# A macaron transformer layer: an earlier start of the small loads, squares on two engines, and an output stored slice by slice

## The chip, the cores and the metric

The kernel runs on all 8 cores of one Trainium2 chip. Each core computes one of the 8 sequences of the batch (2048 tokens, 1024 features) with no exchange between cores. The metric is device microseconds of the slowest core.

## What is computed

```python
x = x + 0.5 * ffn(layernorm(x))
x = x + attn(layernorm(x))          # 16 heads of 64, LoRA of rank 8 on qkv and on the projection
x = x + 0.5 * ffn(layernorm(x))     # the same ffn and the same weights

def ffn(x):
    gf = global_net(x.mean(axis=1))               # three small layers, once per sequence
    out = x
    for _ in range(3):
        tf = coupling_net(out)                    # 1024 -> 1024 -> 512 -> 256 -> 1, gelu
        c = 0.1 + adaptive_range * (0.7*gf + 0.3*tf - 0.5) * 2
        out = out + c * twist(out)
    return out
```

The softmax of the attention is `softmax(q @ k.T / 8)`.

## The kernel before

The whole of x stays in SBUF for the length of the kernel, features on the 128 partitions, as `xr`: 8 chunks of 128 features by 2048 tokens in float32. The host hands x over transposed, as `xT`, and takes `y` in the same layout. A small scheduler class, `Sched`, collects the instructions of each engine in program order and puts waits on semaphores where the code asks for them (`S.wait`); `S.dma_batch` makes an engine wait until every DMA that was issued so far on a semaphore has landed. Every DMA from SyncE counts on the one semaphore `hw`, those from GpSimd on `sw` and `sw2`; `te`, `ac`, `ve` and `gp` count the compute engines.

**The start.** SyncE issues the 8 loads of `xr` (line 347, 1 MB each). GpSimd loads the weights of the feed-forward net from the start (line 354). `load_bias_cols` (line 359) then loads the biases of that net through SyncE, one column of 128 values per DMA, 8 for `b1s`, 4 for `b2s`, 2 for `b3s`, 4 for `gb1s` and 2 for `gb2s`, and begins each of these five groups with `S.dma_batch("sync", "hw")`. Three DMAs of one value each into `sc8` end this chain (lines 391 to 395). VectorE scales two of these values (lines 417 and 419) before anything else of its work on x, and then begins the first layer norm.

**The layer norm**, `emit_ln` (line 422): for each chunk VectorE casts x to bfloat16 (line 430), ScalarE squares it (line 433), and TensorE sums both over the partitions with a column of ones (lines 439 and 442). Two buffers of each kind alternate. VectorE and ScalarE wait once for all of x (`x_loaded`, lines 780 and 781).

**The feed-forward net**, `emit_ffn` (line 558): 8 slices of 256 tokens, two in flight, three cycles each. `emit_tail` ends a cycle; in the third it adds half of the result into the slice's columns of `xr` (line 724).

**The bounds**, lines 1045 to 1102, stand between the q and k projections and the attention. The norms of q and k bound the softmax: for each of 8 chunks of `Qs`, then of `Ks`, ScalarE squares 128x2048 values into `qsq` (line 1053), and TensorE sums the squares by head (line 1062). ScalarE waits for these matmuls before it squares the next chunk into the same buffer. Into every second chunk `emit_wbuild` (line 1014) is woven: it adds the LoRA product to a block of the projection's weights, 8 matmuls (line 1027) and 8 operations of VectorE (line 1032), which read the block `wpf` that SyncE loaded (line 1005, 512 KB) and write `wstage`. GpSimd stores `wstage` to HBM as `wph` (line 1039). SyncE loads the next `wpf` when a block is built; VectorE waits for the store of `wstage` to land before it writes the next. So 16 chunks carry 8 builds. A maximum over the tokens (line 1070) ends the q half and the k half.

**The end.** When the last tail is done, SyncE stores `y` from `xr` with 8 DMAs of 1 MB (line 1331).

Of the kernel before, what the change touches and what calls it, by code (L numbers as in the profile page):

```python
# [6 lines left out]
BF16 = mybir.dt.bfloat16  # L7
AF = mybir.ActivationFunctionType
ALU = mybir.AluOpType
# [121 lines left out]
def build_program(T=2048):  # L131
    CH = 8
    D = CH * 128
    SL = T // 8
# [39 lines left out]
    M = Mem(nc)  # L174
# [51 lines left out]
    ao = A0  # L226
    def alloA(name, shape, dtype):
        nonlocal ao
        t = M.at(name, shape, dtype, ao)
        ao += ((int(np.prod(shape[1:])) * mybir.dt.size(dtype) + 31) // 32) * 32  # L230
        return t
# [3 lines left out]
    PT1 = alloA("PT1", [128, 2 * QBL], BF16)  # L235
    lrow0 = alloA("lrow0", [1, 2 * QBL], F32)
    lrow1 = alloA("lrow1", [1, 2 * QBL], F32)
    araw0 = alloA("araw0", [64, 2 * QBL], BF16)
    araw1 = alloA("araw1", [64, 2 * QBL], BF16)
    qsq = M.at("qsq", [128, T], BF16, A0)  # L240
    assert ao <= A0 + CH * T * bf16b

    co = C0
# [92 lines left out]
    S = Sched(nc)  # L336
# [5 lines left out]
                act_func_set_id=NLE_IDX, ins=[], outs=[])))  # L342
    for s in ("hw", "sw", "sw2", "te", "ac", "ve", "gp"):
        S.sem(s)

    for c in range(CH):
        S.op("sync", lambda e, c=c: e.dma_start(
            xr[:, c * T:(c + 1) * T], xT[c * 128:(c + 1) * 128, :]),
            inc="hw", n=16)
    x_loaded = S.tok("hw")  # L350

    def load_w_chunks(dst, src, ncols, nch, tag):
        for c in range(nch):
# [65 lines left out]
    S.op("vector", lambda e: e.tensor_scalar_mul(sc(SC_GB3H), sc(SC_MB), 0.5),  # L419
         inc="ve", reads=("sc8",), writes=("sc8",))  # L420

    def emit_ln(want_gc):
        prev_mm = []
        for c in range(CH):
            xb = xbf if c % 2 == 0 else xbf2
            xq = xsq if c % 2 == 0 else xsq2
            if c >= 2:
                S.wait("vector", prev_mm[c - 2])
                S.wait("scalar", prev_mm[c - 2])
            S.op("vector", lambda e, c=c, xb=xb: e.tensor_copy(  # L430
                xb[:], xr[:, c * T:(c + 1) * T]), inc="ve",
                writes=(xb.name,))
            S.op("scalar", lambda e, c=c, xq=xq: e.activation(
                xq[:], xr[:, c * T:(c + 1) * T], AF.Square), inc="ac",
                writes=(xq.name,))
            S.wait("tensor", S.tok("ve"))
            S.wait("tensor", S.tok("ac"))
            for (o, n) in nslices(T):
                S.op("tensor", lambda e, c=c, o=o, n=n, xb=xb: e.matmul(  # L439
                    PS[0:1, o:o + n], onesc_b[:], xb[:, o:o + n],  # L440
                    start=(c == 0), stop=(c == CH - 1)))
                S.op("tensor", lambda e, c=c, o=o, n=n, xq=xq: e.matmul(
                    PS[0:1, 2048 + o:2048 + o + n], onesc_b[:], xq[:, o:o + n],
                    start=(c == 0), stop=(c == CH - 1)))
            prev_mm.append(S.close("tensor", "te"))
        sums_tok = S.tok("te")

        S.wait("scalar", sums_tok)
        S.op("scalar", lambda e: e.activation(
            v_row[:], PS[0:1, 0:T], AF.Square, scale=inv_d), inc="ac",  # L450
            writes=("v_row",))
        S.wait("vector", sums_tok)
        S.wait("vector", S.tok("ac"))
        S.op("vector", lambda e: e.scalar_tensor_tensor(
            v_row[:], PS[0:1, 2048:2048 + T], inv_d, v_row[:],
            ALU.mult, ALU.subtract), inc="ve", reads=("v_row",),
            writes=("v_row",))
        var_tok = S.tok("ve")
        S.wait("scalar", var_tok)
        S.op("scalar", lambda e: e.activation(  # L460
            v_row[:], v_row[:], AF.Ln, bias=1e-5), inc="ac",
            reads=("v_row",), writes=("v_row",))
        S.op("scalar", lambda e: e.activation(
            a_row[:], v_row[:], AF.Exp, scale=-0.5), inc="ac",
            reads=("v_row",), writes=("a_row",))
        S.wait("vector", S.tok("ac"))
        S.op("vector", lambda e: e.scalar_tensor_tensor(
            b_row[:], PS[0:1, 0:T], -inv_d, a_row[:], ALU.mult, ALU.mult),
            inc="ve", reads=("a_row",), writes=("b_row",))
        rows_tok = S.tok("ve")  # L470

        gc_tok = None
        if want_gc:
            S.op("vector", lambda e: e.reduce_sum(
                sc(SC_MB), b_row[:], axis=AX.X), inc="ve", reads=("b_row",),
                writes=("sc8",))
            S.op("vector", lambda e: e.tensor_scalar_mul(
                sc(SC_MB), sc(SC_MB), 1.0 / T), inc="ve", reads=("sc8",),
                writes=("sc8",))
            S.wait("tensor", S.tok("ve"))  # L480
            S.op("tensor", lambda e: e.matmul(
                PS[0:128, 3072:3073], ones_f[:], sc(SC_MB),
                start=True, stop=True), inc="te")
            S.wait("vector", S.tok("te"))
            S.op("vector", lambda e: e.tensor_copy(meanb_col[:],
                 PS[0:128, 3072:3073]), inc="ve", writes=("meanb_col",))
            S.wait("tensor", S.tok("ve"))
            for (o, n) in nslices(T):
                S.op("tensor", lambda e, o=o, n=n: e.matmul(
                    PS[0:128, 2048 + o:2048 + o + n], ones_f[:],  # L490
                    a_row[0:1, o:o + n], start=True, stop=True))
            abc_tok = S.close("tensor", "te")
            S.wait("vector", abc_tok)
            for c in range(CH):
                S.op("vector", lambda e, c=c: e.tensor_tensor(  # L495
                    gtmp[:], xr[:, c * T:(c + 1) * T], PS[0:128, 2048:2048 + T],
                    ALU.mult), inc="ve", reads=("xr%d" % c,), writes=("gtmp",))
                S.op("vector", lambda e, c=c: e.reduce_sum(  # L498
                    gcsum[:, c:c + 1], gtmp[:], axis=AX.X), inc="ve",
                    reads=("gtmp",), writes=("gcsum",))  # L500
            S.op("vector", lambda e: e.tensor_scalar(
                gcbf[:], gcsum[:], 1.0 / T, meanb_col[:], ALU.mult, ALU.add),
                inc="ve", reads=("gcsum", "meanb_col"), writes=("gcbf",))
            gc_tok = S.tok("ve")
        return rows_tok, gc_tok
# [49 lines left out]
            reads=("sc8",), writes=("sc8",))  # L555
        return S.tok("ve")

    def emit_ffn(rows_tok, ab_tok):
        S.wait("tensor", ab_tok)

        def emit_apply(ctx, bank_guard):
# [122 lines left out]
        def emit_tail(ctx, cyc):  # L684
# [14 lines left out]
            for c in range(CH):  # L699
# [23 lines left out]
                else:  # L723
# [3 lines left out]
                        xr[:, c * T + so:c * T + so + SL], ALU.mult, ALU.add),  # L727
                        inc="ve", reads=("%s%d" % (other.name, c), "xr%d" % c),
                        writes=("xr%d" % c,))
            ctx["state"], ctx["other"] = other, state  # L730
            ctx["cast_toks"] = cast_toks

# [44 lines left out]
        prev()  # L777
        return S.tok("ve")

    S.wait("vector", x_loaded)  # L780
    S.wait("scalar", x_loaded)
    S.wait("vector", consts_tok)
    S.wait("tensor", consts_tok)
    preload_set6()
    rows1, gc1 = emit_ln(want_gc=True)
    S.op("scalar", lambda e: e.preload_act_table(AF.Gelu))
    ab1 = emit_gcnet(gc1, ffnw_sw, ffnw_hw)
    S.wait("tensor", ffnw_hw)
# [261 lines left out]
    for which, src in (("q", Qs), ("k", Ks)):  # L1050
        S.wait("tensor", S.tok("ve"))
        for c in range(CH):
            S.op("scalar", lambda e, c=c, src=src: e.activation(  # L1053
                qsq[:], src[:, c * T:(c + 1) * T], AF.Square), inc="ac",
                writes=("qsq",))
            sq_tok = S.tok("ac")
            if slot % 2 == 1:
                emit_wbuild(slot // 2)
            slot += 1
            S.wait("tensor", sq_tok)  # L1060
            for (o, n) in nslices(T):
                S.op("tensor", lambda e, c=c, o=o, n=n: e.matmul(
                    PS[0:16, o:o + n], selq[:, 16 * c:16 * (c + 1)],
                    qsq[:, o:o + n], start=(c == 0), stop=(c == CH - 1)))
            mm = S.close("tensor", "te")
            S.wait("scalar", mm)
        bounds_mm.append(S.tok("te"))
        S.wait("vector", bounds_mm[-1])
        col = 4 if which == "q" else 5
        S.op("vector", lambda e, col=col: e.reduce_max(  # L1070
            sq32[0:16, col:col + 1], PS[0:16, 0:T], axis=AX.X),
            inc="ve", writes=("sq32",))
# [248 lines left out]
    S.wait("tensor", ffnw2_hw)  # L1321
    S.wait("scalar", ffnw2_hw)
    ab3 = emit_gcnet(gc3, ffnw2_sw, ffnw2_hw)
    ffn2_done = emit_ffn(rows3, ab3)
    ffn2_gp = S.tok("gp")

    S.wait("sync", ffn2_done)
    S.wait("sync", ffn2_gp)
    S.dma_batch("sync", "hw")
    for c in range(CH):  # L1330
        S.op("sync", lambda e, c=c: e.dma_start(
            y[c * 128:(c + 1) * 128, :], xr[:, c * T:(c + 1) * T]),
            inc="hw", n=16)
    S.wait("sync", S.tok("hw"))

    S.build()
# [40 lines left out]
```

How the kernel before makes its waits and increments, by code:

```python
    def replay(self, eng_name, eng):  # L93
        for item in self.q[eng_name]:
            kind = item[0]
            if kind == "op":
                _, fn, inc, val, n = item
                inst = fn(eng)
                if inc is not None:
                    inst.then_inc(self.sems[inc], n)
            elif kind == "wait":
                _, sem, val = item
                eng.wait_ge(self.sems[sem], val)
            elif kind == "drain":
                eng.drain()
```

## Time and profile before

| | us |
|---|---|
| median of 2 runs | 2186.91 (2183.17 to 2190.65) |
| the profiled execution | 2190.55 |
| its span, the slowest core (core 5) | 2189.0 |
| spans of the 8 cores | 2164.9 to 2189.0 |

The profile is that of one execution. Its span runs from the first to the last instruction of the slowest core. Times in its views are us from the start of that span, durations of single instructions are us in a timeline and ns in a group.

### The profile page before, as it was taken

How to read it: one execution, taken by the hardware profiler on the slowest of the kernel's cores; microseconds unless marked ns; L12 is line 12 of the kernel's file. 1: busy time of each engine (PE TensorE's matmuls, PEld its weight loads, DVE VectorE, ACT ScalarE, POOL GpSimd, SP SyncE). 2: the span in 40 equal slices, each digit the busy share in tenths (PEclk: the TensorE clock that was granted, in tenths of full speed). 3: DMA queues.
4: the chain of work that ended last, by engine and by line, in shares of the span. 5: the costliest groups of instructions: out<-in, count | busy, mean ns of one | idle time of the engine just before them, and what ended most of it. 6: DMA issues, size and time to landing. Idle time of an engine off the chain costs nothing.

```text
span 2189.0 us, 27588 instructions; the slowest of 8 cores (2164.9 to 2189.0 us)
## 1 busy us (share of the span) xinstructions
PE 1689.0 (77%) x9194; PEld 817.9 (37%) x9194; DVE 1068.9 (49%) x1705; ACT 994.9 (45%) x1358; POOL 274.3 (13%) x591
## 2 busy tenths in 40 slices
PE   0318888989479888667999999999987169889893
PEld 0106666757123222212222222222222047566662
DVE  0374556564566111223555554554552745656653
ACT  0304444435400000046998878878863135344442
POOL 3002121212010111100000000000005011212120
PEclk9958999989779888757999999999998579999997
DMA  9100000000020222121000000000006100000003
GB/s 225 15 0 1 1 1 1 2 1 1 1 40 0 25 25 20 20 84 32 1 1 10 12 14 15 15 15 10 15 15 102 14 1 1 1 1 1 1 1 154
DMA packets 51950, 49.11 MB, mean 22 GB/s; under 512 B 29782, under 2 KB 44118, under 8 KB 49766
## 3 DMA queue, kind: packets, MB, share of 16 engines
q0 software_dynamic: 35424, 26.34, 7.3%
q1 hardware_dynamic: 16390, 21.00, 3.0%
q8 instruction: 80, 1.31, 0.2%
q14 instruction: 56, 0.46, 0.1%
HBM read 52.68 MB, written 10.49 MB: 29 GB/s over the span
## 4 chain that ended last, share of the span: by engine, by line
PE 59%; DVE 15%; ACT 10%; issue 5%; DMA 5%; DVEq 3%; POOL 1%; SPq 1%; ACTq 0%; POOLq 0%
PE PS L1219 7%; PE PS L603 6%; PE PS L1251 6%; PE PS L950 6%; PE PS L622 6%; PE PS L639 6%; ACT PT L1231 5%; PE PS L1255 4%; DVEq L105 3%; PE PS L855 3%; PE PS L1187 3%; DVE xr L724 2%; DVE atmp L579 2%; DVE gtmp L495 2%; DVE gcsum L498 2%
## 5 line engine op out<-in xcount | busy, mean ns | idle before, releaser
L1231 ACT ACTIVATE PT<-PS,biasP 128x1024 bf16<-128x1024 f32 x512 | 536.2, 1114 | 86.7 <-PE PS L1224 77.8
L1219 PE MATMUL PS<-Qs,Ks 64*128 64x512 bf16 x512 | 195.7, 383 | 31.8 <-ACT PT L1231 18.9
L1271 DVE RECIPROCAL lrow<-lrow 1x1024 f32<-1x1024 f32 x32 | 209.3, 6541 | 2.9
L1251 PE MATMUL PS<-PT,vaug 128*65 128x512 bf16 x512 | 209.0, 408 | 0.4 <-ACT PT L1231 0.4
L1224 PE MATMUL PS<-Qs,Ks 64*128 64x512 bf16 x512 | 200.1, 391 | 0.0
L1255 PE MATMUL PS<-PT,vaug 128*65 128x512 bf16 x512 | 195.6, 382 | 0.0
L639 PE MATMUL PS<-h1b,wcn 128*128 128x256 bf16 x1536 | 180.9, 272 | 0.0
L611 ACT ACTIVATE h1b<-PS,b1s 128x256 bf16<-128x256 f32 x192 | 75.3, 475 | 217.3 <-PE PS L603 217.3
L639 PEld LDWEIGHTS PS<-h1b,wcn 128*128 128x128 bf16 x1536 | 146.9, 98 | 26.2 <-issue 9.8
L1219 PEld LDWEIGHTS PS<-Qs,Ks 64*128 64x128 bf16 x512 | 47.4, 93 | 277.1 <-issue 277.0
L1053 ACT ACTIVATE qsq<-Qs 128x2048 bf16<-128x2048 bf16 x8 | 15.3, 1909 | 252.2 <-DVE Ks L969 224.0
L629 ACT ACTIVATE h1b<-PS,b1s 128x256 bf16<-128x256 f32 x192 | 91.3, 475 | 84.5 <-PE PS L622 84.4
L646 ACT ACTIVATE h2b<-PS,b2s 128x256 bf16<-128x256 f32 x192 | 91.1, 474 | 82.0 <-PE PS L639 81.7
L603 PE MATMUL PS<-srcbA,wcn 128*128 128x256 bf16 x768 | 109.4, 298 | 21.1 <-POOL srcbA L589 20.6
L439 PE MATMUL PS<-xbf,onesc_b 128*1 128x512 bf16 x96 | 40.5, 421 | 98.5 <-DVE xbf L430 76.4
L603 PE MATMUL PS<-srcbB,wcn 128*128 128x256 bf16 x768 | 99.6, 281 | 16.4 <-POOL srcbB L589 15.8
L950 PE MATMUL PS<-xn,wqt 128*128 128x512 bf16 x256 | 81.3, 475 | 23.7 <-DVE Ks L969 18.6
L1251 PEld LDWEIGHTS PS<-PT,vaug 128*65 128x65 bf16 x512 | 55.4, 108 | 118.2 <-issue 118.1
L622 PE MATMUL PS<-srcbA,wcn 128*128 128x256 bf16 x768 | 96.7, 289 | 2.9 <-ACT h1b L611 1.4
L704 DVE TENSOR_TENSOR ttmp<-pingA,PS 128x256 f32<-128x256 f32 x128 | 53.2, 415 | 93.5 <-PE PS L692 93.5
L1169 POOL DMA_DIRECT2D wpt<-wph x32 | 17.6, 550 | 630.4 <-PE PS L1224 590.4
L603 PEld LDWEIGHTS PS<-srcbA,wcn 128*128 128x128 bf16 x768 | 75.5, 104 | 53.3 <-issue 38.8
(164 smaller groups left out, 2565.7 us busy)
## 6 DMA issues: line engine op xcount, KB each, us to landing
xr<-xT SPq DMA_DIRECT2D x8, 1024.0 KB
wpt<-wph POOLq DMA_DIRECT2D x32, 256.0 KB, 2.7
y<-xr SPq DMA_DIRECT2D x8, 1024.0 KB
wcn<-cw POOLq DMA_DIRECT2D x16, 256.0 KB, 10.2
wpf<-Wproj SPq DMA_DIRECT2D x8, 512.0 KB
wcn<-cw POOLq DMA_DIRECT2D x16, 128.0 KB, 23.2
wgc<-gw POOLq DMA_DIRECT2D x16, 128.0 KB, 22.5
Wv_sb<-Wqkv POOLq DMA_DIRECT2D x8, 256.0 KB, 9.2
```

Of the source, the lines that this page charges most:

```text
L603: S.op("tensor", lambda e, mi=mi, kc=kc, srcb=srcb: e.matmul(PS[0:128, mi * 512:mi * 512 + SL], wcn1[:, kc * D + mi * 128:kc * D + (mi + 1 ...
L622: S.op("tensor", lambda e, m=m, mi=mi, kc=kc, srcb=srcb: e.matmul(PS[0:128, mi * 512:mi * 512 + SL], wcn1[:, kc * D + m * 128:kc * D + (m ...
L629: h1e[m] = S.op("scalar", lambda e, m=m, mi=mi: e.activation(h1b[:, m * SL:(m + 1) * SL], PS[0:128, mi * 512:mi * 512 + SL], AF.Gelu, bias ...
L639: S.op("tensor", lambda e, m=m, kc=kc: e.matmul(PS[0:128, m * 512:m * 512 + SL], wcn2[:, kc * (D // 2) + m * 128:kc * (D // 2) + (m + 1) * ...
L646: h2e[m] = S.op("scalar", lambda e, m=m: e.activation(h2b[:, m * SL:(m + 1) * SL], PS[0:128, m * 512:m * 512 + SL], AF.Gelu, bias=b2s[:, m ...
L950: S.op("tensor", lambda e, kc=kc, o=o, n=n, wt=wt, ps0=ps0: e.matmul(PS[0:128, ps0 + o:ps0 + o + n], wt[:, kc * 128:(kc + 1) * 128], xn2[: ...
L1219: S.op("tensor", lambda e, kt=kt, p=p, qo=qo, gs=gs: e.matmul(PS[0:128, 2 * QBL * (gs % 2):2 * QBL * (gs % 2) + QBL], Ks[0:64, p * T + kt ...
L1224: S.op("tensor", lambda e, kt=kt, p=p, qo=qo, gs=gs: e.matmul(PS[0:128, 2 * QBL * (gs % 2) + QBL:2 * QBL * (gs % 2) + 2 * QBL], Ks[64:128, ...
L1231: exp_all[gs] = S.op("scalar", lambda e, gs=gs, pt=pt, p=p: e.activation(pt[:], PS[0:128, 2 * QBL * (gs % 2):2 * QBL * (gs % 2) + 2 * QBL] ...
L1251: S.op("tensor", lambda e, kt=kt, pt=pt, p=p, pv0=pv0: e.matmul(PS[0:65, pv0:pv0 + QBL], vaug[:, kt * H * 65 + 2 * p * 65:kt * H * 65 + (2 ...
L1255: S.op("tensor", lambda e, kt=kt, pt=pt, p=p, pv0=pv0: e.matmul(PS[0:65, pv0 + 512:pv0 + 512 + QBL], vaug[:, kt * H * 65 + (2 * p + 1) * 6 ...
L1271: S.op("vector", lambda e, lrow=lrow: e.reciprocal(lrow[:], lrow[:]), inc="ve", reads=(lrow.name,), writes=(lrow.name,))
```

## The change

Three edits, independent of one another.

1. Each chunk of x gets a semaphore of its own (`x0` to `x7`), and the first layer norm waits chunk by chunk. The loads of x no longer count on `hw`, so the first `dma_batch` of the bias loads has nothing to wait for.
2. The squares of the odd chunks go to VectorE as a multiplication of bfloat16 values, into a second buffer `qsq2` that lies where the attention later has `araw0` and `araw1`. The buffer's next writer waits for its readers: ScalarE for the even chunks, VectorE for the odd ones.
3. `y` is stored by slices: after the third cycle of each slice of the second feed-forward net SyncE issues 8 DMAs of 128 rows by 256 values (128 KB each).

```diff
+    ARAW_OFF = ao
     araw0 = alloA("araw0", [64, 2 * QBL], BF16)
...
+    qsq2 = M.at("qsq2", [128, T], BF16, ARAW_OFF)
...
+    for c in range(CH):
+        S.sem("x%d" % c)
+    x_toks = {}
     for c in range(CH):
         S.op("sync", lambda e, c=c: e.dma_start(
             xr[:, c * T:(c + 1) * T], xT[c * 128:(c + 1) * 128, :]),
-            inc="hw", n=16)
-    x_loaded = S.tok("hw")
+            inc="x%d" % c, n=16)
+        x_toks[c] = S.tok("x%d" % c)
...
-    def emit_ln(want_gc):
+    def emit_ln(want_gc, gates=None):
...
+            if gates is not None:
+                S.wait("vector", gates[c])
+                S.wait("scalar", gates[c])
...
+            if cyc == 2 and store_cb is not None:
+                store_cb(so, S.tok("ve"))
...
-    S.wait("vector", x_loaded)
-    S.wait("scalar", x_loaded)
...
-    rows1, gc1 = emit_ln(want_gc=True)
+    rows1, gc1 = emit_ln(want_gc=True, gates=x_toks)
...
-            S.op("scalar", lambda e, c=c, src=src: e.activation(
-                qsq[:], src[:, c * T:(c + 1) * T], AF.Square), inc="ac",
-                writes=("qsq",))
-            sq_tok = S.tok("ac")
+            qb_ = qsq if c % 2 == 0 else qsq2
+            if c % 2 == 0:
+                S.op("scalar", lambda e, c=c, src=src, qb_=qb_: e.activation(
+                    qb_[:], src[:, c * T:(c + 1) * T], AF.Square), inc="ac",
+                    writes=(qb_.name,))
+                sq_tok = S.tok("ac")
+            else:
+                S.op("vector", lambda e, c=c, src=src, qb_=qb_: e.tensor_tensor(
+                    qb_[:], src[:, c * T:(c + 1) * T],
+                    src[:, c * T:(c + 1) * T], ALU.mult), inc="ve",
+                    writes=(qb_.name,))
+                sq_tok = S.tok("ve")
             if slot % 2 == 1:
                 emit_wbuild(slot // 2)
...
-            S.wait("scalar", mm)
+            if c % 2 == 0:
+                S.wait("scalar", mm)
+            else:
+                S.wait("vector", mm)
...
-    S.wait("sync", ffn2_done)
-    S.wait("sync", ffn2_gp)
-    S.dma_batch("sync", "hw")
-    for c in range(CH):
-        S.op("sync", lambda e, c=c: e.dma_start(
-            y[c * 128:(c + 1) * 128, :], xr[:, c * T:(c + 1) * T]),
-            inc="hw", n=16)
+    def store_slice(so, tok):
+        S.wait("sync", tok)
+        S.dma_batch("sync", "hw")
+        for c in range(CH):
+            S.op("sync", lambda e, c=c, so=so: e.dma_start(
+                y[c * 128:(c + 1) * 128, so:so + SL],
+                xr[:, c * T + so:c * T + so + SL]), inc="hw", n=16)
+
+    ffn2_done = emit_ffn(rows3, ab3, store_cb=store_slice)
```

SyncE at the start of the program, before: the loads of x, and then the bias loads, whose first one waits for `hw`. Line numbers of the changed kernel are 5 to 17 higher.

```order
L347 DMA xr_43<-xT 128x2048 x8
L363 DMA b1s_67<-cb1 128x1 [waits hw]
L363 DMA b1s_67<-cb1 128x1 x7
L363 DMA b2s_68<-cb2 128x1 [waits hw]
L363 DMA b2s_68<-cb2 128x1 x3
```

The same place in the changed kernel.

```order
L352 DMA xr_43<-xT 128x2048 x8
L368 DMA b1s_67<-cb1 128x1 x8
L368 DMA b2s_68<-cb2 128x1 [waits hw]
L368 DMA b2s_68<-cb2 128x1 x3
L368 DMA b3s_69<-cb3 128x1 [waits hw]
```

The first bias load has lost its wait; the waits between the groups of bias loads stay.

VectorE at the start of the bounds, before: the last piece of the preparation (the shuffles of `ApjT`), the first two builds and the start of the third.

```order
L991 STREAM_SHUFFLE ApjT_123<-aptmp_124 32x128 x8
L1032 SCALAR_TENSOR_TENSOR wstage_128<-PS,wpf_122 128x128 [waits te] x8
L1032 SCALAR_TENSOR_TENSOR wstage_128<-PS,wpf_122 128x128 [waits sw2,te]
L1032 SCALAR_TENSOR_TENSOR wstage_128<-PS,wpf_122 128x128 [waits te] x7
L1032 SCALAR_TENSOR_TENSOR wstage_128<-PS,wpf_122 128x128 [waits sw2,te]
```

The same place in the changed kernel.

```order
L999 STREAM_SHUFFLE ApjT_124<-aptmp_125 32x128 x8
L1068 TENSOR_TENSOR qsq2_83<-Qs_111 128x2048
L1040 SCALAR_TENSOR_TENSOR wstage_129<-PS,wpf_123 128x128 [waits te] x8
L1068 TENSOR_TENSOR qsq2_83<-Qs_111 128x2048 [waits te]
L1040 SCALAR_TENSOR_TENSOR wstage_129<-PS,wpf_123 128x128 [waits sw2,te]
L1040 SCALAR_TENSOR_TENSOR wstage_129<-PS,wpf_123 128x128 [waits te] x7
```

A square of 2048 columns now stands ahead of each build on VectorE, from the second on behind a wait for the matmuls of the odd chunk before; the wait for the store of `wstage` (`sw2`) stands behind the square.

TensorE at the same place, before: the sums of chunk 0, a build, the sums of chunks 1 and 2, the next build.

```order
L1062 MATMUL PS<-qsq_82,selq_88 16x512 [waits ve,ac]
L1062 MATMUL PS<-qsq_82,selq_88 16x512 x3
L1027 MATMUL PS<-Bp_sb_125,ApjT_123 128x128 [waits hw,sw]
L1027 MATMUL PS<-Bp_sb_125,ApjT_123 128x128
L1027 MATMUL PS<-Bp_sb_125,ApjT_123 128x128 [waits ve] x6
L1062 MATMUL PS<-qsq_82,selq_88 16x512 [waits ac]
L1062 MATMUL PS<-qsq_82,selq_88 16x512 x3
L1062 MATMUL PS<-qsq_82,selq_88 16x512 [waits ac]
L1062 MATMUL PS<-qsq_82,selq_88 16x512 x3
L1027 MATMUL PS<-Bp_sb_125,ApjT_123 128x128 [waits hw,ve]
L1027 MATMUL PS<-Bp_sb_125,ApjT_123 128x128
```

The same place in the changed kernel.

```order
L1078 MATMUL PS<-qsq_82,selq_89 16x512 [waits ve,ac]
L1078 MATMUL PS<-qsq_82,selq_89 16x512 x3
L1035 MATMUL PS<-Bp_sb_126,ApjT_124 128x128 [waits hw,sw]
L1035 MATMUL PS<-Bp_sb_126,ApjT_124 128x128
L1035 MATMUL PS<-Bp_sb_126,ApjT_124 128x128 [waits ve] x6
L1078 MATMUL PS<-qsq2_83,selq_89 16x512 x4
L1078 MATMUL PS<-qsq_82,selq_89 16x512 [waits ac]
L1078 MATMUL PS<-qsq_82,selq_89 16x512 x3
L1035 MATMUL PS<-Bp_sb_126,ApjT_124 128x128 [waits hw,ve]
L1035 MATMUL PS<-Bp_sb_126,ApjT_124 128x128
```

The order is the same; the sums of the odd chunks read `qsq2` and wait for nothing any more but what the build ahead of them has waited for.

## Rows read from the trace of the kernel before

**Rows 1.** The page: its first line, and the chain that ended last.

```profile
span 2189.0 us, 27588 instructions; the slowest of 8 cores (2164.9 to 2189.0 us)
...
PE 59%; DVE 15%; ACT 10%; issue 5%; DMA 5%; DVEq 3%; POOL 1%; SPq 1%; ACTq 0%; POOLq 0%
```

**Rows 2.** Timeline of SyncE's DMA issues: start, time to issue, engine, line, count.

```profile
1.06 4.59 SPq L347 DMA_DIRECT2D xr<-xT  x8
41.42 7.09 SPq L363 DMA_DIRECT2D b1s<-cb  x8
57.48 1.82 SPq L363 DMA_DIRECT2D b2s<-cb  x4
...
66.25 1.75 SPq L363 DMA_DIRECT2D gb1s<-gb  x4
69.66 0.80 SPq L363 DMA_DIRECT2D gb2s<-gb  x2
72.10 0.30 SPq L391 DMA_DIRECT2D sc<-ar  x1
```

**Rows 3.** Timeline of VectorE, 74 to 77 us; idle time before in brackets.

```profile
74.17 0.14 DVE L417 TENSOR_SCALAR sc<-sc 1x1 f32<-1x1 f32 x1 [68.48 <-DMA sc<-gb]
...
74.96 2.36 DVE L430 CAST xbf<-xr 128x2048 bf16<-128x2048 f32 x2 [0.41 <-DVE sc L419]
```

**Rows 4.** Timeline of SyncE's issues on core 6, 40 to 55 us.

```profile
40.77 5.14 SPq L363 DMA_DIRECT2D b1s<-cb  x8
51.59 2.48 SPq L363 DMA_DIRECT2D b2s<-cb  x4
```

**Rows 5.** Windows: stretch, length, five engines' busy time, PE clock, DMA share, GB/s.

```profile
36.00:40.00 4.00, 0.00 (x0) 0.00 (x0) 0.00 (x0) 0.00 (x0) 0.00 (x0) 1.00 1.05 254
...
56.00:60.00 4.00, 0.00 (x0) 0.00 (x0) 0.00 (x0) 0.00 (x0) 0.00 (x0) 1.00 1.15 143
```

**Rows 6.** Timeline of all engines in the bounds, 939 to 951 us.

```profile
939.63 1.87 PE L1062 MATMUL PS<-qsq,selq 128*16 128x512 bf16 x4 [2.19 <-ACT qsq L1053]
...
941.63 1.91 ACT L1053 ACTIVATE qsq<-Qs 128x2048 bf16<-128x2048 bf16 x1 [2.14 <-PE PS L1062]
941.87 0.68 DVE L1032 SCALAR_TENSOR_TENSOR wstage<-PS,wpf 128x128 bf16<-128x128 f32 x2 [5.78 <-PE PS L1027]
...
944.41 0.67 DVE L1032 SCALAR_TENSOR_TENSOR wstage<-PS,wpf 128x128 bf16<-128x128 f32 x2 [0.17 <-PE PS L1027]
...
944.57 1.87 PE L1062 MATMUL PS<-qsq,selq 128*16 128x512 bf16 x4
...
945.70 0.55 POOL L1039 DMA_DIRECT2D wph<-wstage  x1 [8.41 <-DVE wstage L1032]
946.58 1.91 ACT L1053 ACTIVATE qsq<-Qs 128x2048 bf16<-128x2048 bf16 x1 [3.04 <-PE PS L1062]
```

**Rows 7.** DMA issues with us to landing: 915 to 1005 us, then 999 to 1006.

```profile
wph<-wstage POOLq DMA_DIRECT2D x8, 256.0 KB, 4.6
...
wph<-wstage POOLq DMA_DIRECT2D x1, 256.0 KB, 2.4
```

**Rows 8.** Timeline of VectorE where the q half ends, 964 to 970 us.

```profile
964.63 2.28 DVE L1070 TENSOR_REDUCE sq<-PS 16x1 f32<-16x2048 f32 x1 [1.47 <-PE PS L1062]
969.38 0.68 DVE L1032 SCALAR_TENSOR_TENSOR wstage<-PS,wpf 128x128 bf16<-128x128 f32 x2 [2.48 <-PE PS L1027]
```

**Rows 9.** The tile gtmp: its multiplications; ns least, median, most.

```profile
L495 DVE TENSOR_TENSOR gtmp<-xr,PS x8: 2289/2289/2289, 116.5 to 149.8; 128x2048 f32<-128x2048 f32 x8
```

**Rows 10.** Timeline of VectorE and SyncE at the end; a window, columns as in rows 5.

```profile
2154.77 0.42 DVE L724 SCALAR_TENSOR_TENSOR xr<-pongA,xr 128x256 f32<-128x256 f32 x1
...
2166.73 0.42 DVE L724 SCALAR_TENSOR_TENSOR xr<-pongB,xr 128x256 f32<-128x256 f32 x1
2167.34 8.43 SPq L1331 DMA_DIRECT2D y<-xr  x8
...
2188.00:2189.00 1.00, 0.00 (x0) 0.00 (x0) 0.00 (x0) 0.00 (x0) 0.00 (x0) 0.50 0.09 33
```

More of the change, by code:

```diff
@@ L556, in emit_gcnet, with emit_ffn @@
         return S.tok("ve")
-    def emit_ffn(rows_tok, ab_tok):
+    def emit_ffn(rows_tok, ab_tok, store_cb=None):
         S.wait("tensor", ab_tok)
@@ L1061, in build_program @@
             for (o, n) in nslices(T):
-                S.op("tensor", lambda e, c=c, o=o, n=n: e.matmul(
+                S.op("tensor", lambda e, c=c, o=o, n=n, qb_=qb_: e.matmul(
                     PS[0:16, o:o + n], selq[:, 16 * c:16 * (c + 1)],
-                    qsq[:, o:o + n], start=(c == 0), stop=(c == CH - 1)))
+                    qb_[:, o:o + n], start=(c == 0), stop=(c == CH - 1)))
             mm = S.close("tensor", "te")
-            S.wait("scalar", mm)
+            if c % 2 == 0:
+                S.wait("scalar", mm)
+            else:
+                S.wait("vector", mm)
         bounds_mm.append(S.tok("te"))
@@ L1323, in build_program @@
     ab3 = emit_gcnet(gc3, ffnw2_sw, ffnw2_hw)
-    ffn2_done = emit_ffn(rows3, ab3)
-    ffn2_gp = S.tok("gp")
-    S.wait("sync", ffn2_done)
-    S.wait("sync", ffn2_gp)
-    S.dma_batch("sync", "hw")
-    for c in range(CH):
-        S.op("sync", lambda e, c=c: e.dma_start(
-            y[c * 128:(c + 1) * 128, :], xr[:, c * T:(c + 1) * T]),
-            inc="hw", n=16)
+    def store_slice(so, tok):
[6 more added lines that the diff above has]
+    ffn2_done = emit_ffn(rows3, ab3, store_cb=store_slice)
     S.wait("sync", S.tok("hw"))
```

## The prediction

> **What bounds the kernel now.** I read the page first: a span of 2189.0 us, in which the chain that ended last is 59% TensorE, and only 5% of it waits for a DMA [rows 1]. The change touches none of the large matmul stages. It touches three places, so I went to each of them in the timeline.
>
> The start. SyncE issues the loads of x within 5 us, then nothing until 41.42, because the first bias load waits for all of x. From there the small loads follow one another: `b1s` lands at 57.48, where the next group is issued, `gb1s` goes out at 66.25, `gb2s` at 69.66, the last three from 72.10 [rows 2]. VectorE has been idle for 68.48 us when the last one releases it at 74.17, and only then does it cast x, at 74.96 [rows 3]. So the layer norm waits for the chain of small loads, not for x, which had landed by 41.42.
>
> The bounds. One period, from the first operation of a build to the build after it, follows from the two sums in it: sums of an even chunk at 939.63 for 1.87 us; a square on ScalarE at 941.63, which lies beside the build (941.87 to 945.08 on VectorE, 3.21 us); sums of the odd chunk at 944.57 for 1.87; a square at 946.58 for 1.91, with TensorE waiting; and again 1.87 of sums [rows 6]. That adds up to 9.0 us a period. Eight builds give eight of them.
>
> The end. VectorE ends at 2167.15 (2166.73 + 0.42). SyncE issues the store at 2167.34; in the last microsecond of the span, 2188 to 2189, 33 GB/s are left of it [rows 10]. So 21.7 us at the end are store and nothing else.
>
> **The change part by part.**
>
> *Small loads.* On VectorE the order stays: the two scalings at 74.17 come ahead of the first cast, so waiting for x by chunks brings nothing by itself. What moves is SyncE: the 8 DMAs of `b1s` are issued behind the loads of x, at some 6 us instead of 41.42. If they are served behind x, they begin when x ends. What they save is the release of SyncE and the way of a first DMA. For that I use two groups that ran with the weights landed: 4 DMAs of `gb1s` took 3.41 us (66.25 to 69.66), 2 of `gb2s` 2.44 [rows 2]; so one more DMA costs 0.49, and 1.47 is fixed. Gain from this: 1.5 to 2 us. From above: on core 5 `b1s` took 16.06 us from its first issue to its landing, on core 6 10.82 [rows 2, 4], while the weights still came at 143 GB/s [rows 5]. Without their traffic 8 DMAs would take 1.47 + 8 x 0.49 = 5.4, which would end `b1s` at 46.8, 10.7 earlier; but then the next group would meet the weights, so I take 8 us as the upper end. From below: minus 1, if 1024 tiny elements in the queue hold up the tail of x or the weights; x itself cannot be what VectorE waits for. I take 2, which is the nearer to the fixed cost. The chunk waits of VectorE and ScalarE cost nothing: x is there by then.
>
> The Trainium skill ("DMA: Bandwidth & Descriptors", Queues, rings and completion order) has it that each DMA engine consumes the descriptors of one ring in order, and takes turns between rings. No row of this trace shows two groups of SyncE's DMAs in flight together. By that rule the small loads stay behind x, and the sum is the one above.
>
> *Squares on two engines.* The even chunks' squares on ScalarE can now run a chunk ahead, so TensorE would go from the odd sums straight to the even sums: 944.57 + 1.87 + 1.87 = 948.3 instead of some 950.4. That is 2.1 us a period. But the next build needs more than TensorE. It needs the stored `wstage`: GpSimd issues that store at 945.70 [rows 6], and it takes 4.6 us to land while `wpf` is being loaded beside it (2.4 without) [rows 7]. 945.70 + 4.6 = 950.3, against the next build's first operation on VectorE one period after 941.87, at 950.87. So 0.5 us of the 2.1 comes through, and then the build waits for its own DMAs. There are 7 intervals between builds. The one between the q and the k half does not gain: there TensorE waits for the maximum at 964.63 (2.28 us), then makes one group of sums, and the build follows at 969.38 [rows 8]; no square stands in it. 6 x 0.5 = 3 us. Before the first build and after the last one nothing changes, since the sums of chunk 1 come behind the build anyway.
>
> The new square on VectorE costs at most 2.29 us, as the multiplication of 2048 float32 values does [rows 9]. It starts when the odd sums end, at 946.5, and so ends by 948.8, under the landing at 950.3; with that cover gone it would cost up to 2.3 us in six intervals, minus 14. From both sides for the whole edit: 0 to 6 x 2.1 = 12.6. The Trainium skill ("VectorE: DVE Perf Modes", The perf-mode tier table) gives bfloat16 `tensor_tensor` in SBUF twice the rate, 1224 ns for 2048. No row here shows it; by that the square would end at 947.7, and the sum is the same.
>
> *Store by slices.* Seven slices are stored beside the work of the later ones. The store ahead of the last slice is issued at about 2155.2 and has 12 us until the last slice is done [rows 10]. What is left at the end is 1 MB: 8 issues and the landing of the last. An issue took 0.57 us in the loads of x, 0.44 in `gb1s` [rows 2], 1.05 in the store of before [rows 10]. I take 0.57: 4.6 us, and 1.47 + 0.49 for the last to land. 2167.34 + 4.6 + 2.0 = 2173.9, against 2189.0: 15 us. The bytes alone need less: 8.4 MB went out in some 20 us, so 1 MB takes 2.5. Bounds: 11 (issues of 1.05) to 16 (0.44).
>
> **The sum.** 2 + 3 + 15 = 20 us. Against the profiled execution: 2190.55 - 20 = 2170.6. That one lies 3.6 above the median, so from the median: 2186.9 - 20 = 2167 us, which is 0.9% less. A measurement of this kernel can tell about 2% from no change, 44 us.
>
> **The rivals.**
>
> 1. *The small loads pass x.* If the chain of small loads runs while x streams in, VectorE casts each chunk as it lands. Then at least 74.17 - 41.42 = 33 us go, and the total is 2136, faster by 2.3%. For it: the loads are issued early and are tiny. Against it: five groups, each waiting for the one before, would have to get through while the DMA engines are full at 254 GB/s [rows 5]. 0.07.
>
> 2. *The slice store pays each landing in turn.* If each of the 8 DMAs of 128 KB moves only when the one before has landed, 8 x 1.96 = 15.7 us remain, and the end gives 6 instead of 15: 2176. Against it: the four `gb1s` took 0.49 each in a row [rows 2]. 0.08. The Trainium skill ("DMA: Bandwidth & Descriptors", Anatomy of one DMA) speaks for large transfers with a fixed 2.0 us plus bytes/436e3 per DMA; paid in turn that is an estimated 18.4 us, a gain of 3, and a total of 2179.
>
> 3. *The bounds gain all of it.* If the store of `wstage` and the load of `wpf` land within 3 us when nothing is in their way, the period falls to 6.9, 12.6 us in place of 3: 2157. For it: the last store landed in 2.4 us alone [rows 7]. Against it: every earlier one met the 512 KB of `wpf`. 0.08.
>
> 4. *Slower: the slice stores stand in the way of the second feed-forward net.* Seven stores of up to 6.6 us each read `xr` while VectorE works in it. If each held VectorE up for its whole length, 46 us would be lost against 20 gained: 2213, slower by 1.2%. It decides from 2.9 us a store, where the gain is used up. Against it: a square on ScalarE takes 1.91 us at 941.63, ahead of the build's transfers, and 1.91 at 946.58, while they run [rows 6]. 0.03.
>
> **How the numbers follow.** My forecast has 0.74, the rivals 0.07, 0.08, 0.08 and 0.03. Its own gains run from 10 to 30 us; with rivals 2 and 3 and the 4 us by which the runs of before lie about their median, the range is 2152 to 2180. It leaves out rivals 1 and 4. Faster by over 2%: rival 1, 0.07. Slower by over 2%: a third of rival 4, 0.01. The rest, 0.92, lies within 2%.
>
> **What would show it.** `b1s` is issued before 15 us and `b2s` at some 55; VectorE's first scaling comes at about 72. In the bounds, builds follow one another at 8.5 us, 9.5 across the q and k halves, and what VectorE waits for ahead of a build is a DMA (`wph`), where it was TensorE. The last issue of the store lies some 5 us behind VectorE's last operation, and the span ends about 7 us behind that operation. The forecast is wrong if the first cast comes before 60, if the period of the builds is under 8 or over 9.2 us, if the span ends over 11 us behind VectorE, or if the feed-forward stages change in length.

## The result and the profile after

The changed kernel takes 2164.34 us (median of 11 runs), the kernel before 2187.69 us in the same comparison (10 runs): a ratio of 0.9901, with an interval of 0.9883 to 0.9918. The medians take in all runs; the ratio leaves out those in which the cores of a die ran longer at a lower granted clock (the share of its full clock that TensorE was granted). By the ratio that is 21.7 us less (17.9 to 25.6). I had forecast 2167 us, from a sum of 20 us in three parts. So the whole came out as forecast; what each part gave is read from the profile, stage by stage.

The page of the changed kernel, its first line and its chain that ended last, in answer to [rows 1]:

```profile
span 2161.6 us, 27653 instructions; the slowest of 8 cores (2151.9 to 2161.6 us)
...
PE 59%; DVE 15%; ACT 9%; issue 5%; DMA 5%; DVEq 3%; SPq 1%; POOL 1%; ACTq 0%; POOLq 0%
```

The shares are all but the same. The three places are too small a part of the span to move them, so the stages have to be read one by one.

**The start.** The timeline of SyncE's DMA issues in the changed kernel (`b1s` is line 368 now), in answer to [rows 2]:

```profile
1.07 4.19 SPq L352 DMA_DIRECT2D xr<-xT  x8
5.31 27.36 SPq L368 DMA_DIRECT2D b1s<-cb  x8
49.33 2.47 SPq L368 DMA_DIRECT2D b2s<-cb  x4
59.69 0.80 SPq L368 DMA_DIRECT2D b3s<-cb  x2
62.15 1.75 SPq L368 DMA_DIRECT2D gb1s<-gb  x4
...
67.99 0.30 SPq L396 DMA_DIRECT2D sc<-ar  x1
```

and of VectorE, in answer to [rows 3]:

```profile
70.11 0.14 DVE L422 TENSOR_SCALAR sc<-sc 1x1 f32<-1x1 f32 x1 [64.41 <-DMA sc<-gb]
...
70.96 2.36 DVE L438 CAST xbf<-xr 128x2048 bf16<-128x2048 f32 x2 [0.47 <-DVE sc L424]
```

The same timeline of the kernel before has, between the lines of [rows 2]:

```profile
63.20 0.80 SPq L363 DMA_DIRECT2D b3s<-cb  x2
```

The first bias load goes out at 5.31, and `b1s` has landed by 49.33, 8 us earlier than in [rows 2]. But the next group then takes 10 us (49.33 to 59.69) where it took 6 (57.48 to 63.20), and in the end the chain is 4 us ahead on this core. By the medians of the eight cores `b2s` is issued 5.3 us earlier, at 49.7 in place of 55.0, and `b3s` only 1.7 us earlier, at 60.2 in place of 61.8. VectorE still waits 64 us for the last small load.

**The bounds.** The timeline of all engines around the second build (line 1040 is the build on VectorE, 1035 that on TensorE, 1068 the new square, 1078 the sums, 1047 the store), in answer to [rows 6]:

```profile
931.06 0.68 DVE L1040 SCALAR_TENSOR_TENSOR wstage<-PS,wpf 128x128 bf16<-128x128 f32 x2 [0.17 <-PE PS L1035]
...
931.22 3.26 PE L1078 MATMUL PS<-qsq,selq 128*16 128x512 bf16 x8
...
932.36 0.58 POOL L1047 DMA_DIRECT2D wph<-wstage  x1 [13.50 <-DVE wstage L1040]
...
933.20 1.23 DVE L1068 TENSOR_TENSOR qsq<-Qs 128x2048 bf16<-128x2048 bf16 x1 [1.47 <-PE PS L1078]
...
936.62 0.27 PE L1035 MATMUL PS<-Bp_sb,ApjT 8*128 8x128 bf16 x2 [2.14 <-DMA wpf<-Wproj]
937.20 0.68 DVE L1040 SCALAR_TENSOR_TENSOR wstage<-PS,wpf 128x128 bf16<-128x128 f32 x2 [2.77 <-DMA wph<-wstage]
...
945.24 0.37 PE L1035 MATMUL PS<-Bp_sb,ApjT 8*128 8x128 bf16 x2 [1.74 <-DMA wpf<-Wproj]
945.82 0.29 DVE L1040 SCALAR_TENSOR_TENSOR wstage<-PS,wpf 128x128 bf16<-128x128 f32 x1 [2.70 <-PE PS L1035]
```

The sums of two chunks now run without a gap (one row of 8 matmuls at 931.22). Then both engines stand: TensorE until 936.62 for the load of `wpf`, VectorE until 937.20 for the store. The wait for squares has become a wait for DMAs. From 937.20 to 945.82 the period is 8.62 us.

**The end.** The timeline of VectorE and SyncE, in answer to [rows 10]:

```profile
2155.51 0.42 DVE L732 SCALAR_TENSOR_TENSOR xr<-pongB,xr 128x256 f32<-128x256 f32 x1
2156.06 3.76 SPq L1348 DMA_DIRECT2D y<-xr  x8
```

VectorE ends at 2155.93, the span at 2161.6: 5.7 us of store in place of 21.9.

### The profile page after: what moved, and what is told of

Same layout as the page of the kernel before. It is cut to its first block, busy times and chain, and to the rows that moved or that the text cites. A ratio compares the mean times of both kernels' runs of the same rounds, so it can differ in the third digit from the quotient of the medians.

```text
span 2161.6 us, 27653 instructions; the slowest of 8 cores (2151.9 to 2161.6 us)
## 1 busy us (share of the span) xinstructions
PE 1683.4 (78%) x9194; PEld 817.8 (38%) x9194; DVE 1078.0 (50%) x1713; ACT 979.5 (45%) x1350; POOL 274.1 (13%) x591
## 4 chain that ended last, share of the span: by engine, by line
PE 59%; DVE 15%; ACT 9%; issue 5%; DMA 5%; DVEq 3%; SPq 1%; POOL 1%; ACTq 0%; POOLq 0%
PE PS L611 7%; PE PS L1238 7%; PE PS L958 6%; PE PS L1270 6%; PE PS L630 6%; PE PS L647 6%; ACT PT L1250 5%; PE PS L1274 4%; DVEq L105 3%; PE PS L863 3%; PE PS L1206 3%; DVE xr L732 2%; DVE atmp L587 2%; DVE gtmp L503 2%; DVE gcsum L506 2%
## 5 line engine op out<-in xcount | busy, mean ns | idle before, releaser
L1063 ACT ACTIVATE qsq<-Qs 128x2048 bf16<-128x2048 bf16 x4 | 7.6, 1910 | 247.9 <-DVE Ks L977 223.5
L447 PE MATMUL PS<-xbf,onesc_b 128*1 128x512 bf16 x96 | 40.3, 420 | 94.5 <-DVE xbf L438 72.4
L712 DVE TENSOR_TENSOR ttmp<-pingA,PS 128x256 f32<-128x256 f32 x128 | 53.1, 415 | 93.7 <-PE PS L700 93.7
L630 PE MATMUL PS<-srcbA,wcn 128*128 128x256 bf16 x768 | 93.7, 283 | 2.9 <-ACT h1b L619 1.4
```

The source lines that it names most:

```text
L630: S.op("tensor", lambda e, m=m, mi=mi, kc=kc, srcb=srcb: e.matmul(PS[0:128, mi * 512:mi * 512 + SL], wcn1[:, kc * D + m * 128:kc * D + (m ...
```

## The experiments

The time of a run is that of its slowest core, and how early a core reaches the bounds differs between the cores of one execution, by some 16 us in the kernel before (915.1 on core 4, 931.5 on core 2, whose granted clocks between 800 and 900 us were 0.91 and 0.82). So a part worth 1 or 2 us is not to be seen in the time of a run. I therefore read four stretches from the timelines of all eight cores of each kernel and took the median: VectorE's first cast of x; its first operation on the finished sums of the first layer norm; the length of the bounds, from the first sums on TensorE to the start of the second maximum; and the end, from VectorE's last operation to the end of the span.

| kernel | first cast, us | sums done, us | bounds, us | end, us | time of the profiled run |
|---|---|---|---|---|---|
| before | 72.9 | 94.3 | 70.4 | 22.4 | 2190.55 |
| changed | 71.4 | 92.9 | 69.3 | 5.7 | 2163.15 |
| e1_loads_only | 72.6 | 93.9 | 70.7 | 24.7 | 2188.45 |
| e2_squares_only | 74.3 | 95.7 | 68.3 | 25.0 | 2185.78 |
| e3_store_only | 73.5 | 94.8 | 70.4 | 5.7 | 2172.51 |
| e4_squares_act | 72.4 | 93.7 | 69.4 | 5.7 | 2164.55 |
| e5_stage2 | 71.4 | 92.4 | 66.7 | 5.7 | 2165.26 |
| e6_wpf2 | 71.3 | 92.2 | 66.3 | 5.7 | 2159.53 |
| e7_both2 | 71.1 | 92.4 | 53.9 | 5.7 | 2150.16 |
| e8_tiny_late | 7.2 | 48.6 | 68.9 | 5.7 | 2124.48 |
| e9_act_queue | 69.5 | 91.0 | 69.5 | 5.7 | 2167.18 |
| e10_last_chunks | 73.2 | 95.1 | 69.6 | 2.2 | 2163.77 |
| e11_best | 7.1 | 49.8 | 53.1 | 2.2 | 2104.26 |

Two of the three stretches between these did not move: from the bounds to the finished sums of the third layer norm 689.1 to 691.4 us in all 13 kernels, from there to VectorE's last operation 469.0 to 470.5. From the finished sums of the first layer norm to the bounds it is 825.8 to 829.0 us in twelve kernels and 835.3 in `e10_last_chunks`. So the time of that run is no shorter than that of the changed kernel, although its end is. Each figure of a stretch is from one execution of a kernel.

**The three edits one by one.** The first, `e1_loads_only`, has the semaphores `x0` to `x7` and the chunk waits alone, the second the squares alone, the third the stores alone; each is the matching part of the diff above on the kernel before.

```diff
-            inc="hw", n=16)
+            inc="x%d" % c, n=16)
```

> Edit 1 alone (a semaphore for each chunk of x). My theory: VectorE still waits for the end of the small loads, so its first cast comes at 70 to 73 us on the eight cores, a median about 2 us earlier than the 73 us of before; the bounds keep their period of 9.0 us and the end its 22 us of store. Time 1 to 3 us under before, no more than the noise of one run. Rival (gating by chunks lets the layer norm begin with x): the first cast comes before 45 us and some 30 us go.

The first cast comes at 72.6, 0.3 us earlier than before. One execution scatters by more than that: the seven kernels that have edit 1 and the old place of the scalings, with the loads on SyncE, lie between 71.1 and 73.2 (median 71.4), the three without it between 72.9 and 74.3 (median 73.5). So the edit is worth some 1.5 to 2 us; the two ranges overlap a little, so more than that cannot be said. The rival, a layer norm that begins with x, falls.

> Edit 2 alone (odd squares on VectorE, second buffer). My theory: builds are bound by their own DMAs; from the first build to the next maximum the periods are 8.4 to 9.1 us, and the bounds (first sums of TensorE to the second maximum) take 1 to 3 us less than the 70.4 us of before. Rival (the sums and the squares set the pace): periods near 6.9 us and 12 us less.

The bounds take 68.3 us, 2.1 less. On core 3 six periods run from 8.36 to 9.08 us, and the one across the q and k halves is 9.45. The theory holds; the rival, 12 us, falls.

> Edit 3 alone (store by slices). My theory: this carries nearly all of the gain. The span ends 5 to 7 us behind VectorE's last operation, where it was 21.9; time 15 to 17 us under before, ratio 0.992 to 0.993; the second feed-forward net keeps its length within 1 us. Rival (the three edits add up to less than what was measured, and the stores change a stage too): ratio at or under 0.990, and another stage that shrinks.

The end takes 5.7 us, 16.7 less, and the second feed-forward net keeps its length (469.0 us against 469.2). The time, 2172.51 and 2172.42 in two runs, lies 12 us under the 2184.93 of before on this chip: less than the 15 to 17 that I expected, a ratio of 0.994 where I had 0.992 to 0.993. The rival, 0.990 or less, does not show. But two runs are few, and the slowest core of this execution reached the bounds at 932 us, late in the usual spread. What the stage shows is clear, the whole time is not.

**Is it the second engine or the second buffer?** `e4_squares_act` leaves all squares on ScalarE:

```diff
-            if c % 2 == 0:
-                S.op("scalar", lambda e, c=c, src=src, qb_=qb_: e.activation(
...
+            S.op("scalar", lambda e, c=c, src=src, qb_=qb_: e.activation(
+                qb_[:], src[:, c * T:(c + 1) * T], AF.Square), inc="ac",
+                writes=(qb_.name,))
```

> The changed kernel, but all squares stay on ScalarE, in the same two buffers. My theory: it is the second buffer that lets the sums follow one another, and the DMAs that stop them; VectorE's help is not needed. The bounds take as long as in the changed kernel (69.1 us) within 1 us. Rival (the second engine is what brings the gain): the period goes back to 9.0 us and the bounds to 70.4.

69.4 us against 69.3: the second buffer does it. That VectorE takes half of the squares neither gains nor costs time that shows here.

**Which DMA holds the builds?** `e5_stage2` gives the built block two buffers, `e6_wpf2` gives two to `wpf`, `e7_both2` both, each buffer with a semaphore of its own:

```diff
+    wstageB = M.at("wstageB", [128, CH * 128], BF16, A0 + 8192)
+    wpfB = M.at("wpfB", [128, CH * 128], F32, A0 + 12288)
...
-        if wst_tok[0] is not None:
-            S.wait("vector", wst_tok[0])
+        if m >= 2:
+            S.wait("vector", wst_toks[m - 2])
...
-        if m + 1 < CH:
-            emit_wpf_dma(m + 1)
+        if m + 2 < CH:
+            emit_wpf_dma(m + 2)
```

> The changed kernel with two buffers for the built block (wstage), so that a build no longer waits for the store of the one before. My theory: both of a build's DMAs land together, so the load of wpf holds the next build almost as long as the store did; the periods stay at 8.3 to 8.7 us, the bounds at 67 to 69.3 us. Rival (the store alone is the bound): periods near 6.9, bounds near 58.

> The changed kernel with two buffers for wpf, loaded two builds ahead, so that a build no longer waits for its own load; the wait for the store of wstage stays. My theory: the store still lands some 5.2 us behind a build's last operation, since it still meets a load of 512 KB; periods 8.3 to 8.8 us. Rival (the load of wpf alone is the bound): periods near 6.9, bounds near 58.

> Both of these buffers doubled. My theory: no DMA is left in the way; TensorE goes from sums to build to sums, a period is 1.87 + 1.87 + 3.2 = 6.9 us, six of the seven intervals shrink and the bounds come to 56 to 60 us; ratio to the kernel before 0.984 to 0.986. Rival (VectorE sets the pace, with square, build and drains): periods of 7.5 to 8 us. Rival (DMA traffic itself is the limit): periods at 8.3 or more still.

The waits in the bounds (who waited for what: us in total, times, longest), first of `e5_stage2`, then of `e6_wpf2`:

```profile
PE PS L1038 <- DMA wpf<-Wproj: 12.0, 6, 2.7
```

```profile
DVE wstage L1044 <- DMA wph<-wstage: 14.4, 5, 3.4
```

With the wait for the store gone, TensorE waits for the load, and the other way round: 66.7 and 66.3 us, 2.6 and 2.9 less than the changed kernel. With both gone 53.9, 15.4 less, nearly three times the sum of the two. The two DMAs land at almost the same time, so taking one away uncovers the other: in the rows of the changed kernel a build starts on VectorE 0.58 us after TensorE is let go by the load, at 937.20 as at 945.82, although the store is named at 937.20. `e5_stage2` gained a little more than I expected (66.7 us, where I had 67 to 69.3). In `e6_wpf2` the last interval of every core is 6.3 to 6.7 us: there no load of `wpf` is left to run beside the store. The timeline of `e7_both2` on TensorE and VectorE:

```profile
959.27 3.58 PE L1084 MATMUL PS<-qsq,selq 128*16 128x512 bf16 x8
...
962.79 0.39 PE L1042 MATMUL PS<-Bp_sb,ApjT 8*128 8x128 bf16 x2
...
963.18 0.68 DVE L1047 SCALAR_TENSOR_TENSOR wstageB<-PS,wpfB 128x128 bf16<-128x128 f32 x2 [0.70 <-PE PS L1042]
...
965.89 3.58 PE L1084 MATMUL PS<-qsq,selq 128*16 128x512 bf16 x8
...
969.79 0.67 DVE L1047 SCALAR_TENSOR_TENSOR wstage<-PS,wpf 128x128 bf16<-128x128 f32 x2 [0.70 <-PE PS L1042]
```

Sums, build and sums follow one another on TensorE without a wait for a DMA, and 963.18 to 969.79 is 6.61 us. So the rivals fall, VectorE at 7.5 to 8 us and DMA traffic at 8.3. The whole runs at 0.9836 of the kernel before (0.981 to 0.9863).

The bounds are shorter than the 56 to 60 us that I expected, and TensorE's clock has a part in it. Between the first and the last build the granted clock of the kernel before is 0.50 on all eight cores, the level of 1.2 GHz; in `e7_both2`, where TensorE stands less, it is 0.56 to 0.64 in the mean of that stretch. Eight sums on core 4, first at 0.52 and then, after two more builds and eight more sums in which TensorE never stood for over 0.5 us, at 0.75, so partly at 2.4 GHz (windows 923.5 to 927.0 and 935.9 to 938.4):

```profile
923.46 3.57 PE L1084 MATMUL PS<-qsq,selq 128*16 128x512 bf16 x8
...
935.93 2.44 PE L1084 MATMUL PS<-qsq,selq 128*16 128x512 bf16 x8
```

The periods of the eight cores, without the one across the halves, run from 5.33 to 6.62 us, 6.24 in the mean, where the changed kernel has 8.74. The period of 6.61 us above ran at 0.50. Six like it would have given some 13 us of the 15.4, by my estimate, and the higher clock the other 2.

**What holds the first layer norm?** `e8_tiny_late` moves VectorE's two scalings, and their wait for the last small load, behind the first layer norm:

```diff
-    S.wait("vector", tiny_tok)
-    S.op("vector", lambda e: e.tensor_scalar_mul(sc(SC_B4H), sc(SC_T0), 0.5),
...
     rows1, gc1 = emit_ln(want_gc=True, gates=x_toks)
+    S.wait("vector", tiny_tok)
+    S.op("vector", lambda e: e.tensor_scalar_mul(sc(SC_B4H), sc(SC_T0), 0.5),
...
+    S.wait("scalar", S.tok("ve"))
```

The mean over the tokens takes a slot of its own in `sc8` (`SC_MN`), so that it does not overwrite the loaded bias.

> The changed kernel with VectorE's two scalings of the small values moved behind the first layer norm (the mean takes a slot of its own). My theory: what held the layer norm was that VectorE's queue stood behind the last small load; now the first cast comes at 7 to 12 us, the last one right behind the last chunk of x at 41 to 43, the sums end by 46, and 44 to 48 us of the whole go; ratio to the kernel before 0.968 to 0.972. Rival (the sums on TensorE or the biases and weights hold it anyway): under 25 us go, and VectorE or TensorE waits for a DMA behind the layer norm.

VectorE's timeline in this kernel, first and last cast, the first operation on the sums, and the first of the two scalings:

```profile
8.66 1.33 DVE L432 CAST xbf<-xr 128x2048 bf16<-128x2048 f32 x1 [2.96 <-DMA xr<-xT]
...
41.89 1.23 DVE L432 CAST xbf<-xr 128x2048 bf16<-128x2048 f32 x1 [3.15 <-DMA xr<-xT]
48.63 2.28 DVE L456 SCALAR_TENSOR_TENSOR v_row<-PS,v_row 1x2048 f32<-1x2048 f32 x1 [5.51 <-ACT v_row L451]
...
106.51 0.14 DVE L789 TENSOR_SCALAR sc<-sc 1x1 f32<-1x1 f32 x1
```

Every cast now waits for its own chunk of x, the last one comes at 41.89, and the scalings at 106.51 wait for nothing. TensorE ends the sums at 46.5 in the median, where I had said 46, and VectorE's first operation on them comes 44 us earlier than in the changed kernel; the ratio to the kernel before is 0.9718 (0.9699 to 0.9736). I had expected 0.968 to 0.972; the rival falls.

**Why are the small loads late?** `e9_act_queue` issues the same chain from ScalarE:

```diff
-            S.op("sync", lambda e, c=c, dst=dst, src_r=src_r: e.dma_start(
-                dst[:, c:c + 1], src_r[c]), inc="hw", n=16)
+            S.op(eng, lambda e, c=c, dst=dst, src_r=src_r: e.dma_start(
+                dst[:, c:c + 1], src_r[c]), inc=sem, n=16)
```

> The changed kernel with the small loads of the start issued by ScalarE instead of SyncE, in the same chain with the same waits. My theory: in the changed kernel they stood behind the loads of x, because both are issued by SyncE; from another engine they no longer do, the first group lands well before x (before 35 us, where it was about 49), and the first cast comes 5 to 25 us earlier than the 71.4 us of the changed kernel. Rival (the traffic of x and of the weights holds the small loads, from whatever engine they come): the first group lands at 45 us or later and the cast at 68 or later.

The timeline of ScalarE's issues:

```profile
1.06 5.93 ACTq L368 DMA_DIRECT2D b1s<-cb  x8
42.87 2.23 ACTq L368 DMA_DIRECT2D b2s<-cb  x4
52.42 1.01 ACTq L368 DMA_DIRECT2D b3s<-cb  x2
60.49 1.78 ACTq L368 DMA_DIRECT2D gb1s<-gb  x4
```

My theory falls here. Issued at 1.06, with none of SyncE's loads ahead of it, `b1s` still lands only at 42.87, and the first cast comes at 69.5, 1.9 us earlier than in the changed kernel. On the landing neither text was right (I said before 35, the rival 45 or later), on the cast the rival was right.

What holds the small loads shows in the packets that the DMA queues moved between 6 and 38 us (packets, MB, share of the 16 engines), first SyncE's queue in the changed kernel, then those of SyncE, GpSimd and ScalarE in `e9_act_queue`:

```profile
q1 hardware_dynamic: 946, 6.95, 68.5%
```

```profile
q1 hardware_dynamic: 939, 6.78, 68.6%
q0 software_dynamic: 889, 1.62, 31.5%
q10 hardware_dynamic: 945, 0.00, 1.9%
```

In the changed kernel 848 of SyncE's 946 packets are rows of x (6.95 MB at 8 KB a row), so `b1s`, with its 1024 values, does stand behind x. From ScalarE it no longer does, but then its queue moves about as many packets as each of the two others, and no more: 945 of 4 bytes, beside 939 of SyncE, of which 828 are rows of x, and 889 of GpSimd with weights. `b1s` has as many values as x has rows, 1024, and lands when x does (42.87, and 42.63 for the last chunk of x). The Trainium skill ("DMA: Bandwidth & Descriptors", Queues, rings and completion order) says that one ring's descriptors are taken in order and that rings take turns; the near equal counts, and the landing 6.5 us earlier from the other engine (42.87 against 49.33), agree.

**The rest of the end.** `e10_last_chunks` stores each chunk of the last slice when VectorE has finished it:

```diff
+                    if store_cb is not None and so == (NSL - 1) * SL:
+                        store_cb(so, S.tok("ve"), (c,))
```

> The changed kernel with the last slice stored chunk by chunk, each as VectorE finishes it. My theory: of the 5.7 us behind VectorE's last operation some 3.5 are the issue of eight DMAs and the rest is one DMA's way; now only one DMA is left at the end, 2.2 to 3 us, so 2.7 to 3.5 go. Rival (the end is the way of a DMA and the end of the program, whatever is stored): 5 us or more remain.

VectorE's last operation in its timeline, and the span of that core:

```profile
2159.58 0.42 DVE L732 SCALAR_TENSOR_TENSOR xr<-pongB,xr 128x256 f32<-128x256 f32 x1
```

```profile
core 6: 2162.2 us, clock 0.899
```

2.2 us remain of 5.7, as expected: one issue and its way. The time of the run, 2163.77, does not show it; its stretch ahead of the bounds was longer, as said under the table.

**All together.** `e11_best` is `e7_both2`, `e8_tiny_late` and `e10_last_chunks` in one.

> All that helped together: scalings behind the layer norm, both buffers of the builds doubled, the last slice stored by chunks. My theory: the gains lie in different stages and add up: 2164 - 44 - 15 - 3 = 2102, ratio to the kernel before 0.958 to 0.965. Rival (something between the stages takes part of it back): above 0.967.

2104.26 us in the profiled run, and a ratio of 0.9611 to the kernel before (0.9589 to 0.9633), which beats both kernels. Each stretch has, within 1.2 us, the length that it had alone (49.8 for 48.6, 53.1 for 53.9, and 2.2 us), so the gains add up, as the theory has it.

## Why the prediction was right

Its sum was right, and so were its places; one of its three terms was right in size only, and one was too large. By the medians over the cores:

| term | forecast | measured | where it is read |
|---|---|---|---|
| small loads | 2 | 1.5 | first cast 72.9 to 71.4 |
| squares | 3 | 1.2 | bounds 70.4 to 69.3 |
| store | 15 | 16.7 | end 22.4 to 5.7 |
| sum | 20 | 19.4 | 21.7 in the time, 17.9 to 25.6 |

*Small loads.* The step that carried the forecast was that chunk waits bring nothing while two scalings stand ahead of the first cast in VectorE's queue. `e8_tiny_late` shows it by moving them. The size of the term was right, but by luck: the fixed cost of a first DMA, from which I had it, is not what the rows show. I had `b2s` go out at some 55; by the medians it went out at 49.7, 5.3 us earlier than before and not 2, and the next group gave 3.6 us of that back, as it took 10.4 in place of 6.8. In both kernels that group landed at 60 to 62, when the weights came to their end too (the last at 62 in both, by the medians). So I take the end of the weights to set the end of the chain; no experiment changed the weights. That the loads are served behind x was right for the changed kernel, but it is not the whole reason that they are late: `e9_act_queue` has them late without that. Rival 1, small loads that pass x, fell.

*Squares.* That the squares would hand their wait on to the builds' DMAs was right; this was the step that kept the term from 12.6 us, and `e7_both2` gives 15.4 once both DMAs are out of the way, some 2 of them by the clock. The term was mis-sized: "So 0.5 us of the 2.1 comes through". I let the store's landing alone release the build, and on the instant. In the rows above, a build ends at 931.74 and the next build begins on VectorE at 937.20, 5.46 us later, where I had 5.22 (950.3 from 945.08); and the load of `wpf`, which I had left out, ends the wait in other periods, as at 945.24. On core 3 the six periods run from 8.35 to 9.03 and are 8.72 us in the mean, not 8.5, so half of the gain of a period was left. Rival 3 fell. The new square took 1.23 us, as the Trainium skill has it ("VectorE: DVE Perf Modes", The perf-mode tier table, 1224 ns), and lay under the wait.

*Store.* Right, a little on the short side: the 8 issues took 3.76 us, 0.47 each, where I had taken 0.57 from the loads of x; the rest, some 1.8 us to the end of the span, was near my 2.0. Rival 2, each landing paid in turn, fell: 5.5 us from the first issue to the end of the span, against 15.7. The Trainium skill's fixed 2.0 us per DMA ("DMA: Bandwidth & Descriptors", Anatomy of one DMA), which the page gives for DMAs that GpSimd issues, is not paid eight times over here: SyncE's eight stores were done in those 5.5 us. Rival 4, slower, fell: the second feed-forward net took 469.4 us with the stores beside it, 469.2 without.

That 2.3 us of the 21.7 have no stage is within the interval of the measurement. The store of before may hold them: its end took 22.4 us in the execution that the table compares with, but 24.7 and 25.0 in `e1_loads_only` and `e2_squares_only`, which store in the same way, so this term can be worth up to 19 us. What makes that length vary stays open.

## What to carry to other kernels

A finer wait helps only if the waiting instruction is the first in its engine's queue that is not ready: look for what stands ahead of it, here two operations on single values, with their wait for the last small load, that cost 44 us. When a stall between two engines is removed, look up every other thing that the next instruction needs, and when each of them lands; if two land together, taking one away shows little, and only both tell what the stall was worth. A final store costs what is left when the last data are ready, so store what is finished early and keep the last piece small.

## What the runs showed of the hardware that I had not expected

Issuing is not free when a queue has much ahead of it: the 8 loads of `b1s`, 4 KB in all, held SyncE's issue for 27.36 us behind the loads of x (5.31 to 32.67), while the same eight took 3.94 us later in the same execution, at 1661.43, with nothing of x ahead of them.

Loads of many tiny elements are slow beside other traffic out of all proportion to their bytes: some 42 us for the 4 KB of `b1s` from ScalarE in `e9_act_queue`, against 3.4 us for the 2 KB of `gb1s` with nothing beside it [rows 2]. What counts there is packets and not bytes: 945 of 4 bytes went through in the time in which SyncE's queue moved 939, most of them of 8 KB.

The last slice left more slowly than the whole of y did before. In windows of the changed kernel's end (columns as in rows 5):

```profile
2157.00:2158.00 1.00, 0.00 (x0) 0.00 (x0) 0.00 (x0) 0.00 (x0) 0.00 (x0) 0.50 0.81 271
2158.00:2159.00 1.00, 0.00 (x0) 0.00 (x0) 0.00 (x0) 0.00 (x0) 0.00 (x0) 0.50 0.80 268
```

That is 270 GB/s at a DMA share of 0.8, where the store of before moved 8.4 MB in some 20 us, 417 GB/s, at a share of about 1. Its rows have 1 KB in place of 8, but that need not be the reason: SyncE issued 128 KB every 0.47 us, which is 279 GB/s, so the issue can be what held it. No run tells the two apart. With 1 MB left at the end it does not matter; for a store that cannot be hidden it would.
